# Routing weights spread over an expert's partitions by row-broadcast transfers instead of one-hot products

## The edit

The products with `pick` go, with the table itself and the two-part `rw_s`. TensorE transposes the gates as they are (16 columns), ScalarE copies them to `rw_t`, and the SP queue copies one row of `rw_t` to 64 partitions of `mx_s`, twice per pair of experts (256 transfers in all, 128 in each mixture layer). `mx_s` has eight places, filled by the transfers and multiplied in place by VectorE. A place is refilled once the "og" products of its last use are done. The "bc" events stay in `ORDER` for VectorE, with a cost of 0.0, and no longer take a shared PSUM bank.

```diff
-PE_COST = {..., "rw": 0.9, "bc": 0.23, "og": 0.87}
+PE_COST = {..., "rw": 0.9, "bc": 0.0, "og": 0.87}
-SHARED = [e for e in ORDER if e[0] in ("nm", "sum", "rw", "bc")]
+SHARED = [e for e in ORDER if e[0] in ("nm", "sum", "rw")]
+SLOTS = 8
-        mx_s = sb("mx_s", [P, RING, CHUNK])
-        rw_s = sb("rw_s", [P, TILES, 4 * E])
-        rw_t = sb("rw_t", [P, 2, CHUNK], F32R)
+        mx_s = sb("mx_s", [P, SLOTS, CHUNK])
+        rw_t = sb("rw_t", [E, 2, CHUNK])
...
+            for s in (3, 5):
+                for c in range(CHUNKS):
+                    for g in range(E // 2):
+                        if g == 0:
+                            sp.wait_ge(sem("rwt_ready", s), nth(s, ("rw", c, 0)))
+                        if nth(s, ("og", c, g)) > SLOTS:
+                            sp.wait_ge(sem("og_done", s), nth(s, ("og", c, g)) - SLOTS)
+                        for side in range(2):
+                            sp.dma_start(mx_s[side * HD:(side + 1) * HD, g % SLOTS, :],
+                                         rw_t[2 * g + side:2 * g + side + 1, c % 2, :].unsqueeze(1).broadcast_to([1, HD, CHUNK])).then_inc(sem(f"spread_in_{g % SLOTS}"), 16)
...
-                pool.wait_ge(sem("gates_kept", s), C0 + CHUNKS)
-                high = rw_s[:, :, 0:E]
-                own.did(nc.gpsimd.tensor_copy(high.bitcast(F32R), gate[:, :, :]))
-                own.settle()
-                nc.gpsimd.tensor_tensor(rw_s[:, :, 2 * E:3 * E], gate[:, :, :], high, ALU.subtract).then_inc(sem("rw_ready", s), 1)
...
-                    pe.wait_ge(sem("rw_ready", s), REP[s] + 1)
+                    pe.wait_ge(sem("gates_kept", s), C0 + c + 1)
...
-                def spread(c, g):
-                    if g == 0:
-                        pe.wait_ge(sem("rwt_ready", s), nth(s, ("rw", c, 0)))
-                    shared_left(("bc", c, g))
-                    nc.tensor.matmul(bank(shared_bank(("bc", c, g))), pick[:, g, :], rw_t[:, c % 2, :], start=True, stop=True).then_inc(sem("bc_done", s), 1)
...
                 def spread(c, g):
-                    dve.wait_ge(sem("bc_done", s), nth(s, ("bc", c, g)))
+                    slot = g % SLOTS
+                    dve.wait_ge(sem(f"spread_in_{slot}"), 2 * 16 * ((nth(s, ("bc", c, g)) - 1) // SLOTS + 1))
                     if g == 0:
                         dve.wait_ge(sem("att_ready", s), ATT * (C0 + c) + 2)
-                    if nth(s, ("bc", c, g)) > RING:
-                        dve.wait_ge(sem("og_done", s), nth(s, ("bc", c, g)) - RING)
-                    v.tensor_tensor(mx_s[:, g % RING, :], bank(shared_bank(("bc", c, g))), att_t[:, c % 2, :], ALU.mult).then_inc(sem("mx_done", s), 1)
+                    v.tensor_tensor(mx_s[:, slot, :], mx_s[:, slot, :], att_t[:, c % 2, :], ALU.mult).then_inc(sem("mx_done", s), 1)
```

More of the change, by code:

```diff
@@ L86, in counted @@
     return REP[s] * CHUNKS, REP[s] * TILES
-PE_COST = {"prep": 0.9, "low": 0.0, "max": 0.23, "nm": 0.22, "st": 0.46, "pv": 0.86, "sum": 0.9, "rw": 0.9, "bc": 0.23, "og": 0.87}
+PE_COST = {"prep": 0.9, "low": 0.0, "max": 0.23, "nm": 0.22, "st": 0.46, "pv": 0.86, "sum": 0.9, "rw": 0.9, "bc": 0.0, "og": 0.87}
 PV_LAG = 2
@@ L256, in program @@
         sim_l = sb("sim_l", [P, E], F32R)
-        pick = sb("pick", [P, E // 2, P], F32R)
         ident_b = sb("ident_b", [P, P], BF16)
@@ L465, in experts @@
                     normalised(s, par, par)
-                own.settle()
-                for tile, value in ((rw_s[:, :, :], 0.0), (rw_t[4 * E:P, :, :].bitcast(F32), 0.0), (k_one[HD:HD + CT, :].bitcast(F32), 1.0), (qkv[:, :, QKV:VONE], 1.0)):
+                pool.wait_ge(sem("xn_ready", s), after(C0 + 1))
+                for tile, value in ((k_one[HD:HD + CT, :].bitcast(F32), 1.0), (qkv[:, :, QKV:VONE], 1.0)):
                     own.did(nc.gpsimd.memset(tile, value))
@@ L753, in shared_left @@
                         pe.wait_ge(sem("rwt_ready", s), nth(s, before))
-                    if before[0] == "bc":
-                        pe.wait_ge(sem("mx_done", s), nth(s, before))
                 def prep(c, n):
@@ L826, in weights @@
                 def weights(c, n):
-                    pe.wait_ge(sem("rw_ready", s), REP[s] + 1)
+                    pe.wait_ge(sem("gates_kept", s), C0 + c + 1)
                     shared_left(("rw", c, n))
                     for t in range(CT):
-                        last = nc.tensor.transpose(bank(shared_bank(("rw", c, n)))[0:4 * E, t * P:(t + 1) * P], rw_s[:, CT * c + t, :], ident[:, :])
+                        last = nc.tensor.transpose(bank(shared_bank(("rw", c, n)))[0:E, t * P:(t + 1) * P], gate[:, CT * c + t, :], ident[:, :])
                     last.then_inc(sem("rwt_done", s), 1)
-                def spread(c, g):
-                    if g == 0:
-                        pe.wait_ge(sem("rwt_ready", s), nth(s, ("rw", c, 0)))
-                    shared_left(("bc", c, g))
-                    nc.tensor.matmul(bank(shared_bank(("bc", c, g))), pick[:, g, :], rw_t[:, c % 2, :], start=True, stop=True).then_inc(sem("bc_done", s), 1)
                 def project_out(c, g):
@@ L846, in project_out @@
                     for t in range(CT):
-                        last = nc.tensor.matmul(bank(5)[:, t * D:(t + 1) * D], mx_s[:, g % RING, t * P:(t + 1) * P],
+                        last = nc.tensor.matmul(bank(5)[:, t * D:(t + 1) * D], mx_s[:, g % SLOTS, t * P:(t + 1) * P],
                                                 wt["wo"][:, g, :], start=(g == 0 and t == 0), stop=(g == E // 2 - 1),
@@ L865, in experts @@
                 for kind, c, n in ORDER[len(EARLY):]:
-                    if kind not in ("low", "add"):
+                    if kind not in ("low", "bc", "add"):
                         {"prep": prep, "max": maximum, "nm": negated, "st": scores, "pv": values, "sum": sums, "rw": weights,
-                         "bc": spread, "og": project_out}[kind](c, n)
+                         "og": project_out}[kind](c, n)
             def heads(s):
@@ L1177, in weights @@
                     if C0 + c > 1:
-                        act.wait_ge(sem("bc_done", s), (E // 2) * (C0 + c - 1))
-                    nc.scalar.activation(rw_t[0:4 * E, c % 2, :], bank(shared_bank(("rw", c, n)))[0:4 * E, :], ACT.Copy).then_inc(sem("rwt_ready", s), 1)
+                        act.wait_ge(sem("mx_done", s), (E // 2) * (C0 + c - 1))
+                    nc.scalar.activation(rw_t[:, c % 2, :], bank(shared_bank(("rw", c, n)))[0:E, :], ACT.Copy).then_inc(sem("rwt_ready", s), 1)
                 prep(1, 0)
@@ L1299, in split_weights @@
                 own.did(v.tensor_copy(wo1_h[:, :], wt["wo1"]))
-                own.did(v.tensor_copy(win2_r[:, :, 0:R], wt["win2"]))
-                then(v.tensor_copy(pick[:, :, :], wt["pick"].rearrange("p (g n) -> p g n", n=P)))
+                then(v.tensor_copy(win2_r[:, :, 0:R], wt["win2"]))
                 own.did(v.tensor_tensor(win2_r[:, :, R:2 * R], wt["win2"], win2_r[:, :, 0:R].bitcast(F32), ALU.subtract))
@@ L1786 @@
         "wo2": (0, P, D), "a_param": (0, P, 1), "sim": (0, P, E), "gates": (0, P, E)},
-    "split": {"wo1": (0, P, O), "win2": (0, P, OC * R), "pick": (0, P, E // 2 * P)},
+    "split": {"wo1": (0, P, O), "win2": (0, P, OC * R)},
     "late": {
@@ L1812, in laid_out @@
     seg[:, 0] = 0.0
-    pick = np.zeros((4, 2, E, E // 2, 2, HD), np.float32)
-    for e in range(E):
-        pick[:2, 0, e, e // 2, e % 2] = 1.0
     q, kk, v = (i[f"L1_ffn_{n}_proj"] for n in "qkv")
@@ L1840, in laid_out @@
         "gates": np.broadcast_to(i["L1_ffn_gates"], (P, E)),
-        "pick": pick.reshape(P, E // 2 * P),
         "wo": i["L1_ffn_o_proj"].reshape(E * HD // P, P, D).transpose(1, 0, 2).reshape(P, E * HD),
```

## What the kernel has to compute

```python
rw = _gating(hidden_states, sim_matrix, gates)                     # [b, t, 16]
q = jnp.einsum('bte,bted->btd', rw, jnp.einsum('btc,ecd->bted', hidden_states, q_proj))
# k and v in the same way; each [b, t, 64]
attn = jnp.einsum('bqk,bkd->bqd', jax.nn.softmax(scores, axis=-1), v)
mixed = attn[:, :, None, :] * rw[..., None]                        # [b, t, 16, 64]
return jnp.einsum('bted,edc->btc', mixed, o_proj)
```

## Where the time went without the edit

| | before |
|---|---|
| median of 3 runs, us | 1142.59 (1141.68 to 1142.79) |
| the profiled execution: its time / its span, us | 1140.05 / 1138.3 |
| TensorE busy, us | 960.7 (84%) |
| VectorE busy, us | 773.4 (68%) |
| ScalarE busy, us | 490.1 (43%) |
| GpSimd busy, us | 345.3 (30%) |
| moved by DMA, MB | 9.51 |
| granted TensorE clock, mean | 0.93 |

### Its profile

One profiled execution on the slowest core, in us unless ns is written; L12 is line 12 of the kernel. 1 busy time (PEld: TensorE's weight loads), 2 busy tenths in 40 slices (PEclk: granted clock), 3 DMA queues, 4 the chain that ended last, 5 costly groups with the idle time before them and its releaser, 6 DMA issues.

```text
span 1138.3 us, 15426 instructions
## 1 busy us (share of the span) xinstructions
PE 960.7 (84%) x5190; PEld 762.5 (67%) x5190; DVE 773.4 (68%) x2146; ACT 490.1 (43%) x1060; POOL 345.3 (30%) x366
## 2 busy tenths in 40 slices
PE   1538773738699999899999997979999899999995
PEld 1426532526599999676677665769999766677664
DVE  4776659576688898766376525769898866467623
ACT  2437482437445455443343225435455533423330
POOL 1526640226656665300000002156666500000000
PEclk9868885768899999899999998989999999999997
DMA  6000000000000000000000000000000000000002
GB/s 226 1 0 1 1 1 1 1 0 1 1 1 1 2 1 1 1 1 1 1 1 1 1 1 1 1 1 1 1 1 1 1 1 1 1 1 1 1 1 74
DMA packets 6336, 9.51 MB, mean 8 GB/s; under 512 B 625, under 2 KB 4721, under 8 KB 6001
## 3 DMA queue, kind: packets, MB, share of 16 engines
q1 hardware_dynamic: 6256, 8.52, 2.3%
HBM read 6.42 MB, written 2.10 MB: 7 GB/s over the span
## 4 chain that ended last, share of the span: by engine, by line
PE 72%; DVE 12%; issue 7%; ACT 6%; POOL 1%; DMA 0%; DVEq 0%; ACTq 0%
PE PS L720 21%; PE PS L813 11%; PE PS L847 10%; PE PS L777 3%; PE PS L801 3%; PE PS L615 3%; PE PS L839 2%; PE PS L802 2%; PE PS L645 2%; PE PS L702 2%; PE PS L822 1%; DVE xn L1348 1%; PE PS L566 1%; DVE acc L1591 1%; PE PS L630 1%
## 5 line engine op out<-in xcount | busy, mean ns | idle before, releaser
L1121 ACT ACTIVATE prod<-PS,gate_s 128x192 f32<-128x192 f32 x384 | 140.1, 417 | 125.2 <-PE PS L720 120.6
L1591 DVE SCALAR_TENSOR_TENSOR acc<-PS,gate_s,acc 128x192 f32<-128x192 f32 x512 | 188.1, 406 | 7.0 <-PE PS L720 5.6
L720 PE MATMUL PS<-wqkv_h,xt_h 128*128 128x384 f32 x512 | 181.4, 354 | 2.4 <-ACT prod L1121 2.3
L720 PE MATMUL PS<-wqkv_l,xt_h 128*128 128x384 f32 x512 | 173.9, 340 | 0.0
L720 PE MATMUL PS<-wqkv_h,xt_l 128*128 128x384 f32 x512 | 173.9, 340 | 0.0
L1162 ACT ACTIVATE p_t<-PS 128x512 f32<-128x512 f32 (+3 forms) x160 | 84.0, 532 | 202.6 <-PE PS L804 122.5
L1660 DVE TENSOR_TENSOR mx_s<-PS,att_t 128x512 f32<-128x512 f32 x128 | 87.3, 687 | 95.1 <-PE PS L839 81.9
L847 PEld LDWEIGHTS PS<-late,mx_s 128*128 128x128 f32 x1024 | 133.7, 193 | 26.7 <-issue 20.8
L813 PE MATMUL PS<-p_t,qkv 128*65 128x512 f32 (+3 forms) x320 | 143.5, 534 | 0.0
L847 PE MATMUL PS<-late,mx_s 128*128 128x128 f32 x1024 | 137.6, 278 | 1.2 <-DVE X L1668 1.2
L1627 DVE TENSOR_REDUCE row_max<-PS 128x1 f32<-128x512 f32 (+3 forms) x160 | 94.3, 608 | 46.8 <-PE PS L777 33.2
(11 more groups left out here) (248 smaller groups left out, 1774.8 us busy)
## 6 DMA issues: line engine op xcount, KB each, us to landing
out_dram<-X SPq DMA_DIRECT2D x1, 2048.0 KB, 8.7
raw<-wqkv_dram SPq DMA_DIRECT2D x1, 1536.0 KB, 6.9
late<-late_dram SPq DMA_DIRECT2D x1, 1024.5 KB, 8.9
raw<-split_dram SPq DMA_DIRECT2D x1, 896.0 KB, 8.8
early<-early_dram SPq DMA_DIRECT2D x1, 745.5 KB, 4.2
w_gx<-w_in_dram SPq DMA_DIRECT2D x8, 1.0 KB, 3.8
w_ga<-w_a_dram SPq DMA_DIRECT2D x8, 1.0 KB, 2.0
X<-x_dram SPq DMA_DIRECT2D x2, 0.5 KB, 9.7
```

The source lines that it names most:

```text
L720: last = nc.tensor.matmul(bank(4 + g % RING)[:, 0:2 * QKV], x_part[:, par, tok], w_part[:, cols], start=(m == 0), stop=(m == 2))
L1121: nc.scalar.activation(prod[:, t % 2, 2 * m + h, :], bank(4 + g % RING)[:, h * QKV:(h + 1) * QKV], ACT.Copy, scale=gate_s[:, par, t, e:e + ...
L1591: last = v.scalar_tensor_tensor(acc[:, q, h, :], y, weight, acc[:, q, h, :], ALU.mult, ALU.add)
```

## Forecast, written ahead of the run

The prediction took the single-queue transfers to bound the kernel: 614 us per layer at 4.8 us each, less 180 and less 211 us of attention, add 837 us, giving about 1980 us, range 1350 to 2080.

## Timing with the edit

New time over old: 1.536, so slower.

| | before | after |
|---|---|---|
| median, us | 1142.13 (4 runs) | 1753.8 (1753.36 to 1754.94, 4 runs) |
| ratio to before | | 1.536 (95% interval 1.533 to 1.539) |
| span of the profiled execution, us | 1138.3 | 1751.6 |
| TensorE busy, us | 960.7 | 1096.3 |
| moved by DMA, MB | 9.51 | 42.52 |

A forecast was written before the change was run, and what follows sets the result against it.

The forecast's parts named there:

- Transfers set the pace where each takes more than 1.4 to 1.6 us: Attention of both mixture layers: 128 transfers per layer, in order from one queue, set the pace unless each finishes within that time.
- the prediction's sum: Both attention parts: 614 us of transfers per layer, less 180 and less 211, add 837 us, giving about 1980 us.
- One transfer takes 4.8 us: Each 128 KB transfer reading one partition 64 times: estimated at 4.8 us, somewhat less than the middle by ratio, 6.2 us.
- 0.55 to 70 us: Bounds on one transfer from the store of X: 0.55 us at its full rate, 70 us at its rate per partition.
- their middle, 6.2 us: Middle by ratio of the bounds 0.55 and 70 us on one transfer, lowered to 4.8 us as the estimate.
- the 614 of the prediction: Time in us that the transfers of one mixture layer need, at 4.8 us for each of 128.
- lengths of 180 and 211 us in the sum: Attention time before the change, taken as 485 to 665 us in layer one and at most 211 us in layer two.
- The Trainium skill's figure: 27.6 GB/s for partitions sharing one port; by that a transfer takes 4.75 us and the kernel about 1970 us.
- Removing the spreading products gives back 20 to 28 us: TensorE in both attention parts: spreading products hold 2% of the chain of waits, about 23 of 1138 us; removal returns 20 to 28.
- The rival, that one partition feeds all DMA engines at 235 KB per us: Transfers hide under attention and 23 us come off the chain, ending near 1118 us; chance of faster 0.22.

## Looking back

### Why the prediction was right, and where its size was off

The kernel became 1.536 times as long, 1753.8 us, because the 256 new transfers each read one partition 64 times, and four neighbouring partitions together gave only 26 to 28 KB per us; with the same transfers reading 64 partitions it took 1128.7 us. The prediction said slower, by transfers that are short of a source; 1753.8 us lies within its 1350 to 2080 us but well below its 1980 us.

- *Transfers set the pace where each takes more than 1.4 to 1.6 us.* Right, though the lower figure rests on a misreading: the prediction took the attention of layer one in the kernel before to last 180 us, to 665 us, and it lasts 205 us, to 690.4. Both layers give 1.6 us (205 and 206 us for 128 transfers), and the prediction's sum becomes 1960 us. No run had transfers just at that pace: at 0.6 us each they hid, at 1.9 us each the kernel took 1205.8 and 1224.0 us. VectorE waited 736.9 us for the transfers, and half of the chain of waits was theirs. With the same transfers reading 64 partitions of a constant tile the kernel took 1128.7 us and a transfer landed in 2.3 us instead of 15.2. With half the bytes in as many packets it took 1205.8 us, at an unchanged 26 to 28 GB/s.
- *One transfer takes 4.8 us.* This is the term that was mis-sized. It met the transfers that follow one from the same group of four partitions: 4.77 to 4.81 us for an issue, 128 KB at 27 KB per us. As far as rows go that was luck: they left 0.55 to 70 us open, and nothing in them fixed the step from their middle, 6.2 us, to 4.8. The step that failed was to take it as the mean of all. The 16 rows lie in four groups, and at each change of group the transfers of two groups overlapped, so that one issue in four took 1.6 to 2.4 us. Four issues took 15.4 to 16.2 us (4.77 + 4.81 + 4.21 + 1.58 and 4.80 + 4.78 + 4.23 + 2.37), not 19.2. Over a layer the 128 issues took 503 us, and 521 us passed from the first issue to the last output product, instead of the 614 of the prediction. These 93 us, twice, are most of the 226 us between 1980 and 1754; lengths of 180 and 211 us in the sum instead of 205 and 206 are 20 of the rest, and transfers that start 10 and 8 us earlier than the spreading products did are another 18.
- *The Trainium skill's figure.* The Trainium skill's page "SBUF — State Buffer", in the section "Door 1: The DMA port swizzle", puts partitions 0 to 3, 4 to 7, 8 to 11 and 12 to 15 on four different ports and measures 27.6 GB/s for one. By that a transfer takes 4.75 us, as the prediction estimated beside its sum. The trace agrees in both, with its 26 to 28 GB/s and its period of four. The same page of the Trainium skill says under "Can I just issue two DMAs to hit both halves?" that two transfers, one on a tile at partition 0 and one on a tile at partition 64, serialize. No run here has such a pair; transfers that each read one row, on different ports by that page, overlapped, with 70 GB/s once all neighbours in the queue read different groups. That order of the rows alone, in the full computation, brought the kernel to 1224.0 us.
- *Removing the spreading products gives back 20 to 28 us.* Right as a price of the products, wrong for this change. Without any transfers, but with the change's order of work, the kernel took 1129.1 us, 12 us under the one before; with the order's cost for the spreading events put back from 0.0 to 0.23 it took 1116.7 us, 25 us under. The share of the chain of waits, 2% or 23 us, had told the size better than the 67.0 us of busy time. The change lost half of it because cost 0.0 moves the first output products of a chunk forward in TensorE's order, right behind the first multiplications that they need: TensorE waited 13.8 us for those, and 2.1 us with the old cost, in one trace of each. The prediction had not looked at this.
- *The rival, that one partition feeds all DMA engines at 235 KB per us.* Its time, 1118 us, is near what the rest of the change can reach (1116.7); its condition was off by a factor of eight to nine.

The granted TensorE clock fell from 1.00 and 0.99 in the attention stretches to 0.72 and 0.71, and the output products took 367 ns on the mean instead of 278. This is not where the loss came from: in these stretches TensorE was busy 274 of 521 us, and the queue issued transfers for 503 of them. Where the transfers read 64 partitions, the clock in the attention was 0.97 and the products took 287 ns on the mean. That the clock fell because TensorE sat idle is argued, not shown by a run of its own.

What stays open: no run read different rows of one group of four partitions within one transfer, so it was not tried whether reading one row again and again has a price beside that of the group. That neighbours on different rows of one group did not add up, and neighbours in different groups did, speaks for the group.

### What to carry to other kernels

Price a transfer by the partitions that it reads as well as by those that it writes: a copy of one row to 64 partitions ran at 27 GB/s, the same bytes from 64 partitions cost nothing that could be measured. Where single rows must be read, let neighbours in the queue come from different groups of four partitions. And when an event leaves an engine's work, check what its estimated cost did in the schedule: setting it to zero here gave away half of the 25 us that the removed products were worth.

### What the runs showed of the hardware that was not expected

- Transfers of one queue overlapped when they read different groups of four partitions: 26 to 28 GB/s within a group, 54 to 57 over 2.9 us at a change, 70 when every neighbour changed. Four groups in turn did not give four times the rate; what held them at 70 is open.
- DMA engines showed as busy for 86% of the attention while they moved 32 to 33 GB/s, where the store of X moves 235 KB per us. The share alone would have read as a nearly full DMA system.
- VectorE's multiplication of 128x512 took 691 ns on the mean with both operands in SBUF, and 687 ns with one in PSUM. Moving the weights out of PSUM gave VectorE nothing.
